# The first batch's inner prelude moved into the second batch's attention heads, nine of its units ahead in the scan, and a feed-forward tile every three units

## The chip, the cores and the metric

The kernel runs on one core of one Trainium2 chip. The core's engines work side by side, each through its own list of instructions in order, and meet at semaphores: TensorE (PE) multiplies and transposes matrices into PSUM banks, VectorE (DVE) and ScalarE (ACT) read PSUM and SBUF, GpSimd (POOL) reads SBUF only, SyncE (SP) issues transfers. The metric is device time in microseconds, the median of several runs; lower is better. Before the change: 778.99 us, median of 3 runs (778.28 to 781.51).

## The reference, cut to what matters

Two layers, each with an attention part and a feed-forward part on the same normalised input. The input has 2 batches of 512 rows of 256.

```python
x  = L0_attn_x                                   # (2, 512, 256)
xn = layernorm(x)
x  = x + L0_attn(xn) + L0_ffn(xn)                # 16 heads over chosen keys; 8 experts, 2 each row
xn = layernorm(x)
x  = x + L1_attn(xn) + L1_ffn(xn)

def L1_attn(x):                                  # a state space scan, 256 channels, 16 states
    xp = x @ W_x                                 # 64 columns for the step, 16 for B, 16 for C
    dt = softplus(xp[..., :64] @ W_dt + b_dt)
    A  = -exp(A_log)
    # for each t:  h = exp(dt_t * A) * h + dt_t * x_t * B_t ;  y_t = sum over states of h * C_t
    return y + x * D_skip

def L1_ffn(x):                                   # 256 -> 1024 -> 256
    h = silu(x @ w_gate) * (x @ w_up)
    # of each group of four values the two largest in magnitude stay, the others become 0
    return sparsify_2to4(h) @ w_down
```

## The kernel before, in words

The program is a row of blocks; at the end of a block all engines wait for one another. Only the last two matter here.

**The attention block** works through 32 heads, 16 of batch 0 and 16 of batch 1. `heads` calls a function `step(h, ...)` on PE, ACT and DVE; step h does the first half of head h+1 (projecting its query, scores), the middle of head h (turning the weights) and the end of head h-1 (weighing values, output matrix). Inside a batch, seven pairs of steps run in a hardware loop. PE projects the query into PSUM bank 0; ACT copies it (`query`), DVE takes the rest. `turned` on ACT and DVE empties the turned weights, `exponential` on ACT and `normalise` on DVE make the softmax of the next head. POOL splits the weights that SP loads into a high and a low part, and adds the experts' results, which it gathered into `xn` and a second buffer `y_pick`; at its end it splits the inner layer's weights w_x and w_dt.

**The inner block** is the second layer. It has a prelude for each batch: the norm (statistics, `norm_root` with Sqrt, `norm_scale`), turning the normalised rows, `x_hi` and `x_lo`, projecting with w_x, turning B and C into rows (`crow`), the steps `dt` by softplus (`absolute`, `softened` with Exp and Ln, `positive`), and turning the steps to get `xdt`, step times input.

Then comes a loop of 32 units, written out. A unit p is one state n of one batch b, given by the list `UNITS`; the first two are of batch 0 (`LEAD = 2`) and then the batches alternate. For a unit, `scale_inputs` on ACT and POOL multiplies `xdt` by B (two row tiles each), `feed` on PE turns the result into banks DB and DB+1, `decay` on ACT makes exp(dt A), `scan` on DVE runs the recurrence, `turn_state` on PE turns the states into banks HB and HB+1, `add_state` on DVE adds half of them times C to `acc`, and for the other half `scale_state` on ACT multiplies and `add_state` on POOL adds into `own`. The lists of the engines are shifted against each other: in loop step p, PE feeds unit p+1 and turns the states of p, DVE scans p and adds p-1, ACT scales the inputs of p+2 and the states of p-1, POOL the same.

Into the loop is set the feed-forward of eight tiles of 128 rows. A tile passes `gate` and `up` (PE, two halves each), `silu` (ACT), `product` (DVE), `magnitude` (ACT), `compare` (DVE, six comparisons of pairs), `count` (PE), `keep` (DVE), `turn_hidden` (PE), `turned` (ACT: four copies, a rounded and a full one for each half), `lo_parts` (POOL: the difference of the two), `down` (PE) and `residual` (DVE). Before the change a tile takes four units (`NW = 4`), and the first tiles begin in the prelude.

The waits that tie the loop together are these:

```python
feed(p, k):        pe.wait_ge(s_scan, 2 * (p - 1) + k + 1)    # unit p-1 scanned: the bank is free
turn_state(p, 1):  pe.wait_ge(hc_ready, 2 * p)                # ACT has scaled the states of p-1
down(i, half):     pe.wait_ge(ht_lo, i + 1)                   # POOL has made the low part
product(i, m):     dve.wait_ge(ht_ps, 2 * i - 2)              # tile i-2 turned: f_hid is free
turned(i, m):      act.wait_ge(ht_ps, 2 * i + m + 1)          # PE has turned this half
```

ACT computes Exp, Silu, Sqrt and Ln from tables, of which it holds one set at a time; the program loads another set where a function needs it (ACT_TABLE_LOAD).

Of the kernel before, what the change touches and what calls it, by code (L numbers as in the profile page):

```python
# [66 lines left out]
def two_layers(nc, x, wq_idx, wk_idx, w_iw, wq, wk, wv, wo, w_router, e_weights,  # L67
# [30 lines left out]
    with ExitStack() as top:  # L98
# [843 lines left out]
        a_ready = sem("m_a_ready")  # L942
        with ExitStack() as c:
# [15 lines left out]
            y_pick = (xn, s("y_pick", [P, NT, D]))  # L959
            pT_h = s("pT_h", [P, 2, TB, S], F32R)  # L960
            pT_l = s("pT_l", [P, 2, TB, S], F32R)
            zero = s("zero", [P, S])
# [37 lines left out]
            def heads(eng, step):  # L1000
# [6 lines left out]
                for b in range(NB):  # L1007
                    with eng.Fori(0, H // 2 - 1) as i:
                        step(i * 2 + (b * H + 1), 1, b, b, b)
                        step(i * 2 + (b * H + 2), 0, b, b, b)  # L1010
# [8 lines left out]
            with nc.Block() as block:  # L1019
                @block.sync  # L1020
                def _(sp):
# [21 lines left out]
                    for b in range(NB):  # L1043
                        for i in range(0 if b else 1, H // 2):
# [8 lines left out]
                            elif n == PIECES:  # L1053
# [10 lines left out]
                def _(pool):  # L1064
# [61 lines left out]
                    for j in range(NT):  # L1126
                        split(FETCH + j)
                        pool.wait_ge(y_in, 16 * NT * PICKS)
                        for m in range(PICKS):
# [5 lines left out]
                                                ALU.add))  # L1135
                    assert n[0] == Y_STEPS * NT
# [4 lines left out]
                    pool.wait_ge(wx_in, 16)  # L1141
                    split_hi(pool, w_xh[:, :, :], w_xs[:, :, :]).then_inc(wx_split, 1)
                    pool.wait_ge(wx_split, 1)
                    pool.tensor_tensor(w_xl[:, :, :], w_xs[:, :, :], w_xh[:, :, :].bitcast(F32),
                                       ALU.subtract).then_inc(wx_split, 1)
                    pool.wait_ge(wd_in, 16)
                    split_hi(pool, w_dh[:, :], w_ds[:, :]).then_inc(wd_split, 1)
                    pool.wait_ge(wd_split, 1)
                    pool.tensor_tensor(w_dl[:, :], w_ds[:, :], w_dh[:, :].bitcast(F32),
                                       ALU.subtract).then_inc(wd_split, 1)  # L1150

                @block.tensor
                def _(pe):
# [3 lines left out]
                    def clear_output():  # L1157

                        pe.wait_ge(s_zero, 1)
                        for m in range(TB // 2):  # L1160
                            pe.matmul(ps[:, WO0 + m, :], ident[:, :], zero[:, :], start=True, stop=False,
                                      skip_group_check=True)

                    def project(h, u, b):
                        pe.wait_ge(wq_ready, h + 1)
# [43 lines left out]
                    def step(h, u, before, now, after):  # L1209
# [15 lines left out]
                        if now is not None:  # L1225
                            turn(h, u, 3)
                        if before is not None:
# [13 lines left out]
                def _(act):  # L1241
# [16 lines left out]

                    def weighed(h, u):
# [3 lines left out]
                    def step(h, u, before, now, after):  # L1263
# [10 lines left out]
                        if now is not None:  # L1274
                            turned(h, u, 2)
                            turned(h, u, 3)
                        if after is not None:
# [788 lines left out]
```

## Time and profile before

| what | before |
|---|---|
| median of 3 runs | 778.99 us |
| the profiled execution | 774.52 us |
| its span, first to last instruction | 772.9 us |
| PE busy | 692.4 us (90%) |
| DVE busy | 584.3 us (76%) |
| ACT busy | 442.3 us (57%) |
| POOL busy | 302.9 us (39%) |
| mean granted clock of PE | 0.963 |

The span is the time from the first to the last instruction of one profiled execution. A share of busy time is a mean over stages that differ; what bounds a stage is read in that stage. In the rows further down, a timeline row has the start in us from the span's start, the duration in us, the engine, the line of the kernel, the operation, what it writes and reads, the shapes and how many instructions in a row are taken together (x4); in brackets the idle time of the engine just before it and what ended it. Durations of PE overlap, since its matmuls are pipelined: the time that a matmul takes of the engine is the distance to the next one's start. PEclk is the clock that was granted to PE, as a share of full speed.

### The profile page before, as it was taken

How to read it: one execution, taken by the hardware profiler on the slowest of the kernel's cores; microseconds unless marked ns; L12 is line 12 of the kernel's file. 1: busy time of each engine (PE TensorE's matmuls, PEld its weight loads, DVE VectorE, ACT ScalarE, POOL GpSimd, SP SyncE). 2: the span in 40 equal slices, each digit the busy share in tenths (PEclk: the TensorE clock that was granted, in tenths of full speed). 3: DMA queues.
4: the chain of work that ended last, by engine and by line, in shares of the span. 5: the costliest groups of instructions: out<-in, count | busy, mean ns of one | idle time of the engine just before them, and what ended most of it. 6: DMA issues, size and time to landing. Idle time of an engine off the chain costs nothing. (4 is left out here: it accounts for less than half of the span.)

```text
span 772.9 us, 14096 instructions
## 1 busy us (share of the span) xinstructions
PE 692.4 (90%) x3926; PEld 566.5 (73%) x3935; DVE 584.3 (76%) x1385; ACT 442.3 (57%) x994; POOL 302.9 (39%) x466
## 2 busy tenths in 40 slices
PE   3899999699999979999999899999775698989876
PEld 2788888366666657888888788888653487878765
DVE  6389998655555538888888789888842599989897
ACT  2276666322222226555665466666537698998973
POOL 6011174300100115666665454522140056555555
PEclk9999999899999999999999999999976799999999
DMA  7343363011111112222111111200000000000001
GB/s 246 103 158 129 128 240 127 21 42 41 51 45 41 40 56 77 68 68 68 55 55 49 35 54 41 57 27 27 0 1 0 1 1 1 2 1 1 1 1 55
DMA packets 34971, 42.80 MB, mean 55 GB/s; under 512 B 4721, under 2 KB 31153, under 8 KB 33905
## 3 DMA queue, kind: packets, MB, share of 16 engines
q1 hardware_dynamic: 32336, 35.21, 14.4%
q0 software_dynamic: 2592, 7.08, 2.7%
q8 instruction: 20, 0.33, 0.2%
q14 instruction: 23, 0.18, 0.1%
HBM read 33.10 MB, written 9.18 MB: 55 GB/s over the span
## 5 line engine op out<-in xcount | busy, mean ns | idle before, releaser
L1255 ACT ACTIVATE sc<-sc,nmax 128x128 f32<-128x128 f32 (+3 forms) x128 | 71.5, 559 | 48.0 <-DVE nmax L1304 47.9
L807 PE MATMUL ps<-ew,xT 128*128 x184 | 84.3, 602 | 0.7 <-ACT xT L840 0.4
L1923 DVE TENSOR_TENSOR_SCAN hs<-da,ps 128x512 f32<-128x512 f32 x64 | 74.8, 1203 | 0.0
L1248 ACT ACTIVATE pT_h<-ps 128x128 fp32r<-128x128 f32 (+3 forms) x128 | 55.0, 429 | 18.3 <-PE ps L1186 15.6
L1304 DVE CUSTOM_DVE_ANT_0 sc<-ps,index 128x128 f32<-128x128 f32 (+3 forms) x128 | 61.8, 485 | 4.5 <-PE ps L59 0.8
L64 POOL TENSOR_SCALAR wq_h<-wq_raw 128x256 fp32r<-128x256 f32 x48 | 19.9, 415 | 113.6 <-PE ps L59 63.2
L1318 DVE TENSOR_TENSOR pT_l<-ps,pT_h 128x128 fp32r<-128x128 f32 (+3 forms) x128 | 61.8, 485 | 3.3 <-ACT pT_h L1248 0.9
L1313 DVE TENSOR_SCALAR sc<-sc,rrec 128x128 f32<-128x128 f32 (+3 forms) x128 | 60.8, 475 | 4.6
L589 DVE SCALAR_TENSOR_TENSOR index<-irelu,small,index 128x128 f32<-128x128 f32 (+3 forms) x128 | 63.4, 553 | 0.8
L57 PE MATMUL ps<-xnT_h,wq_h 128*128 128x512 f32 x128 | 54.3, 424 | 8.6 <-POOL wq_l L437 3.8
L771 POOL DMA_DIRECT2D y_scratch<-e_y x22 | 12.0, 546 | 123.3 <-DVE e_y L870 123.3
L807 PEld LDWEIGHTS ps<-ew,xT 128*128 128x128 f32 x184 | 33.7, 193 | 35.1 <-issue 35.1
L565 ACT ACTIVATE irelu<-ps 128x128 f32<-128x128 f32 (+3 forms) x128 | 51.9, 437 | 11.2 <-PE ps L59 6.6
L1186 PE MATMUL ps<-ident,sc 128*128 128x128 f32 x320 | 56.7, 276 | 0.7 <-DVE sc L1313 0.6
L1679 PE MATMUL ps<-ident,xbt 128*128 128x128 f32 x256 | 40.0, 281 | 13.9 <-DVE hs L1923 13.9
L59 PE MATMUL ps<-xnT_h,wq_l 128*128 128x512 f32 x128 | 51.0, 398 | 0.0
L58 PE MATMUL ps<-xnT_l,wq_h 128*128 128x512 f32 x128 | 50.9, 398 | 0.0
L840 ACT ACTIVATE xT<-ps 128x256 f32<-128x256 f32 x23 | 8.8, 383 | 68.2 <-PE ps L797 68.2
L57 PE MATMUL ps<-kT_h,qT_h 128*128 128x128 f32 (+3 forms) x128 | 44.3, 346 | 2.8 <-DVE qT_l L1296 2.6
L817 PEld LDWEIGHTS ps<-ew,e_hT 128*128 128x128 f32 x184 | 34.9, 190 | 15.1 <-issue 11.5
L1679 PEld LDWEIGHTS ps<-ident,xbt 128*128 128x128 f32 x256 | 30.7, 144 | 20.6 <-issue 15.5
L817 PE MATMUL ps<-ew,e_hT 128*128 x184 | 43.6, 380 | 0.8 <-ACT e_hT L850 0.8
(249 smaller groups left out, 2171.3 us busy)
## 6 DMA issues: line engine op xcount, KB each, us to landing
ew<-in_L_experts SPq DMA_DIRECT2D x8, 1536.0 KB
wq_raw<-in_L_attn_wq SPq DMA_DIRECT2D x32, 128.0 KB, 2.2
wo_raw<-in_L_attn_wo SPq DMA_DIRECT2D x32, 128.0 KB, 2.2
slots_scratch<-zero_row SPq DMA_DIRECT2D x1, 2944.0 KB, 10.7
xg<-slots_scratch SPq DMA_DIRECT2D x23, 128.0 KB, 2.0
y_scratch<-e_y POOLq DMA_DIRECT2D x22, 128.0 KB, 2.0
wq_raw<-in_L_attn_wq_idx SPq DMA_DIRECT2D x16, 128.0 KB, 2.1
xg<-in_L_mlp SPq DMA_DIRECT2D x8, 256.0 KB, 2.8
```

The costliest lines, as they stand in the source:

```text
L57: pe.matmul(out, w_hi, x_hi, start=start, stop=False, **kw)
L589: dve.scalar_tensor_tensor(index[:, j, 0:width(j)], relu[:, j % NR, 0:width(j)], small[:, j, bass.ds(h, 1)], index[:, j, 0:width(j)], ALU. ...
L807: last = pe.matmul(ps[:, bank, :], xT[:, u, k, :], ewf[:, bass.ds(e * WE + (at + k * HE), HE)], start=k == 0, stop=k == KD - 1)
L817: last = pe.matmul(ps[:, 6 + u, 0:D], hT[:, u, c, :], ewf[:, bass.ds(e * WE + (DN0 + c * D), D)], start=c == 0, stop=c == HC - 1)
L1186: last = pe.transpose(ps[:, PT0 + j % 2, n * P:(n + 1) * P], pr[:, u, j, n * P:(n + 1) * P], ident[:, :])
L1248: act.activation(pT_h[:, u, 0:j + 1, j * P:(j + 1) * P], ps[:, PT0 + j % 2, 0:width(j)].rearrange("p (c t) -> p c t", t=P), ACT.Copy).then ...
L1255: act.activation(pr[:, u, j, 0:width(j)], sc[:, u, j, 0:width(j)], ACT.Exp, bias=nmax[:, u, j:j + 1], scale=-1.0, accum_out=rowsum[:, u, j ...
L1304: dve.tensor_tensor_reduce(sc[:, u, j, 0:width(j)], ps[:, S0 + j % 2, 0:width(j)], index[:, b * TB + j, 0:width(j)], -SCALE, 3e38, ALU.add ...
L1313: dve.tensor_scalar(pr[:, u, j, 0:width(j)], pr[:, u, j, 0:width(j)], rrec[:, u, j:j + 1], None, ALU.mult).then_inc(pr_ready, 1)
L1318: dve.tensor_tensor(pT_l[:, u, 0:j + 1, j * P:(j + 1) * P], ps[:, PT0 + j % 2, 0:width(j)].rearrange("p (c t) -> p c t", t=P), pT_h[:, u, ...
L1679: last = pe.transpose(ps[:, DB + k, m * P:(m + 1) * P], xbt[:, p % RB, m, k * P:(k + 1) * P], ident[:, :])
L1923: dve.tensor_tensor_scan(hs[:, p % RH, k, :], da[:, p % RD, k, :], ps[:, DB + k, :], 0.0, ALU.mult, ALU.add).then_inc(s_scan, 1)
```

## The change

- The waits and buffers of the prelude (`crow`, `dt`, `xdt` and the rest) and its functions move up, in front of both blocks, and get the batch as an argument. `dt` shares its place with the second `y_pick`.
- Batch 0's prelude is cut into pieces, and steps 17 to 30 of the heads (`H + 1` to `H + 14`) each get one, on PE, ACT and DVE. All its results in PSUM go to bank 0. The hardware loop of batch 1 is written out for this.
- The weights w_x and w_dt and the small inputs are loaded in the second turn of SP's loop in place of the thirteenth, and POOL splits the weights behind the first gathered tile in place of its end.
- In the inner block `LEAD` is 9: units 0 to 8 are of batch 0. Batch 1's prelude stands in loop steps 0 to 6.
- The feed-forward starts a tile every three units (`APART = 3`); `stage(p, r)` gives the tile that is in its r-th unit.
- Of the four row tiles of a unit's inputs ACT scales one and POOL three; `lo_parts` becomes two halves, `lo_part`.

```diff
+        XT = ((0, 0), (2, 3))
+        XP = (0, 2)
+        CT = (0, 3)
+        DT = ((0, 0), (2, 3))
...
+                    if b + 1 < NB:
+                        with eng.Fori(0, H // 2 - 1) as i:
+                            step(i * 2 + (b * H + 1), 1, b, b, b)
+                            step(i * 2 + (b * H + 2), 0, b, b, b)
+                    else:
+                        for i in range(H // 2 - 1):
+                            step(i * 2 + (b * H + 1), 1, b, b, b)
+                            step(i * 2 + (b * H + 2), 0, b, b, b)
...
+                    def inner(h):
+                        if h == H + 2:
+                            norm_root(act, 0, norm2)
+                        elif h in (H + 3, H + 4):
+                            x_hi(act, 0, h - H - 3)
+                        elif h == H + 5:
+                            projected_hi(act, 0)
+                        elif h == H + 6:
+                            rows_of(act, 0)
+                        elif h in (H + 7, H + 8):
+                            absolute(act, 0, h - H - 7)
+                        elif h == H + 9:
+                            softened_log(act, 0)
+                        elif h == H + 13:
+                            act.wait_ge(al_in, 32)
+                            act.activation(a_neg[:, :, :], a_neg[:, :, :], ACT.Exp).then_inc(s_a, 1)
...
                         if now is not None:
                             turned(h, u, 2)
                             turned(h, u, 3)
+                        if isinstance(h, int):
+                            inner(h)
                         if after is not None:
                             exponential(h + 1, v, 0)
...
-            LEAD = 2
+            LEAD = 9
+            APART = 3
...
+            def stage(p, r):
+
+                t, rest = divmod(p - r, APART)
+                return t if rest == 0 and 0 <= t < NT else None
...
                         if p > 0:
                             add_state(p - 1)
-                        if p % NW == 1:
-                            lo_parts(p // NW)
+                        if p == 1:
+                            skip(1)
+                        if stage(p, 9) is not None:
+                            for m in range(2):
+                                lo_part(stage(p, 9), m)
...
+                            feed(p + 1, 1)
+                        if stage(p, 6) is not None:
+                            count(stage(p, 6), 0)
+                        if stage(p, 7) is not None:
+                            count(stage(p, 7), 1)
                         turn_state(p, 1)
                         turn_state(p, 0)
...
+                        if stage(p, 9) is not None:
+                            down(stage(p, 9), 0)
+                        if stage(p, 10) is not None:
+                            down(stage(p, 10), 1)
+                        if stage(p, 3) is not None:
+                            up(stage(p, 3), 1)
+                        if stage(p, 0) is not None:
+                            gate(stage(p, 0), 0)
+                        if stage(p, 1) is not None:
+                            up(stage(p, 1), 0)
+                        if stage(p, 2) is not None:
+                            gate(stage(p, 2), 1)
+                        if stage(p, 8) is not None:
+                            turn_hidden(stage(p, 8), 0)
+                            turn_hidden(stage(p, 8), 1)
...
+                        if stage(p, 9) is not None:
+                            turned(stage(p, 9), 0)
+                            turned(stage(p, 9), 1)
+                        if stage(p, 3) is not None:
+                            silu(stage(p, 3), 1)
+                        if stage(p, 5) is not None:
+                            magnitude(stage(p, 5), 1)
                         if p + 2 < NU:
                             scale_inputs(p + 2)
+                        if stage(p, 1) is not None:
+                            silu(stage(p, 1), 0)
+                        if stage(p, 4) is not None:
+                            magnitude(stage(p, 4), 0)
                         if p > 0:
                             scale_state(p - 1)
```

On DVE a unit's list is now scan, residual, state addition, product, comparison, keep.

How the rows stand on ScalarE in the middle of the scan, around the four copies of a turned tile (`kT_h` and `xn` take them; `sil` is silu's result, `xbt` the scaled inputs, `xg` and `wq_raw` the scaled states, `f_mag` the magnitudes, `da` the decays). Before:

```order
L1797 ACTIVATE xbt<-index,crow 128x256 x2
L1808 ACTIVATE xg<-ps,crow 128x256 x2
L1822 ACTIVATE f_mag<-f_hid 128x512
L1830 ACTIVATE kT_h<-ps 128x512
L1830 ACTIVATE xn<-ps 128x512
L1830 ACTIVATE kT_h<-ps 128x512
L1830 ACTIVATE xn<-ps 128x512
L1815 ACTIVATE sil<-ps 128x512
L1797 ACTIVATE xbt<-index,crow 128x256 x2
L1808 ACTIVATE wq_raw<-ps,crow 128x256 x2
```

Now, at the same place:

```order
L1879 ACTIVATE da<-dt,a_neg 128x512 x4
L1923 ACTIVATE kT_h<-ps 128x512
L1923 ACTIVATE xn<-ps 128x512
L1923 ACTIVATE kT_h<-ps 128x512
L1923 ACTIVATE xn<-ps 128x512
L1908 ACT_TABLE_LOAD
L1908 ACTIVATE sil<-ps 128x512
L1890 ACTIVATE xbt<-index,crow 128x256
L1901 ACTIVATE xg<-ps,crow 128x256 x2
L1890 ACTIVATE xbt<-index,crow 128x256
L1908 ACTIVATE sil<-ps 128x512
```

The copies stood behind a unit's state scaling; now they stand ahead of it, and a table load and a silu come between.

On GpSimd, around the low part of a turned tile (`kT_l`; `own` is the state addition). Before:

```order
L1515 TENSOR_SCALAR xbt<-index,crow 128x256 x2
L1524 TENSOR_TENSOR own<-own,xg 128x512
L1531 TENSOR_TENSOR kT_l<-xn,kT_h 128x1024
L1515 TENSOR_SCALAR xbt<-index,crow 128x256 x2
L1524 TENSOR_TENSOR own<-own,wq_raw 128x512
```

Now:

```order
L1692 TENSOR_SCALAR xbt<-index,crow 128x256 x3
L1701 TENSOR_TENSOR own<-own,xg 128x512
L1692 TENSOR_SCALAR xbt<-index,crow 128x256 x3
L1701 TENSOR_TENSOR own<-own,wq_raw 128x512
L1709 TENSOR_TENSOR kT_l<-xn,kT_h 128x512 x2
```

The low part still stands behind the state addition, in two halves, with three scaled inputs a unit where there were two.

On ScalarE in the heads of batch 1, between the last turned weights of a head (`pT_h`) and the first exponential of the next (`sc,rowsum`). Before:

```order
L1248 ACTIVATE pT_h<-ps 128x3x128
L1248 ACTIVATE pT_h<-ps 128x4x128
L1254 ISA
L1255 ACTIVATE sc,rowsum<-sc,nmax 128x128
L1254 REGISTER_ALU
L1255 ACTIVATE sc,rowsum<-sc,nmax 128x256
```

Now, in step 25 (`H + 9`):

```order
L1412 ACTIVATE pT_h<-ps 128x3x128
L1412 ACTIVATE pT_h<-ps 128x4x128
L1035 ACTIVATE index<-index 128x1024
L1037 ACT_TABLE_LOAD
L1037 ACTIVATE index<-index 128x1024
L1419 ACT_TABLE_LOAD
L1419 ACTIVATE sc,rowsum<-sc,nmax 128x128
```

The Exp and the Ln of batch 0's steps (`index` is their place) stand there now, with two table loads; the loop's register instructions are gone.

## Rows read from the trace of the kernel before

**Rows 1.** Windows of the inner block; us, busy of PE, PEld, DVE, ACT, POOL, clock.

```profile
560.80:613.20 52.40, 31.88 (x119) 22.92 (x121) 21.26 (x40) 30.68 (x43) 11.68 (x16) 0.70 0.00 1
613.20:772.90 159.70, 138.73 (x962) 122.28 (x968) 143.89 (x201) 131.46 (x252) 87.12 (x96) 0.95 0.02 8
```

**Rows 2.** Timeline of TensorE through one feed-forward tile of the scan.

```profile
653.73 0.47 PE L57 MATMUL ps<-fw_h,xnT_h 128*128 128x512 f32 x1
...
655.21 0.60 PE L1679 MATMUL ps<-ident,xbt 128*128 128x128 f32 x4
655.64 0.60 PE L1629 MATMUL ps<-ident,f_hid 128*128 128x128 f32 x4
656.08 0.60 PE L1679 MATMUL ps<-ident,xbt 128*128 128x128 f32 x4
656.51 1.04 PE L1693 MATMUL ps<-ident,hs 128*128 128x128 f32 x8
657.31 0.48 PE L57 MATMUL ps<-fw_h,xnT_h 128*128 128x512 f32 x1
...
664.91 0.36 PE L57 MATMUL ps<-fw_h,kT_h 128*128 128x256 f32 x1
...
666.42 0.39 PE L57 MATMUL ps<-fw_h,xnT_h 128*128 128x512 f32 x1
```

**Rows 3.** Timeline of VectorE in the scan: one tile, and a later comparison.

```profile
658.64 0.85 DVE L1938 SCALAR_TENSOR_TENSOR acc<-ps,crow,acc 128x256 f32<-128x256 f32 x2
659.41 1.89 DVE L1956 TENSOR_TENSOR index<-f_mag 128x768 bf16<-128x768 f32 x3
661.21 2.32 DVE L1923 TENSOR_TENSOR_SCAN hs<-da,ps 128x512 f32<-128x512 f32 x2
...
664.22 0.68 DVE L1947 TENSOR_TENSOR f_hid<-sil,ps 128x512 f32<-128x512 f32 x1
...
677.22 4.99 DVE L1956 TENSOR_TENSOR index<-f_mag 128x768 bf16<-128x768 f32 x3
```

**Rows 4.** Timeline of ScalarE in the same tile.

```profile
658.40 0.60 ACT L1830 ACTIVATE kT_h<-ps 128x512 fp32r<-128x512 f32 x1
658.88 0.60 ACT L1830 ACTIVATE xn<-ps 128x512 f32<-128x512 f32 x1
...
660.84 0.61 ACT L1815 ACTIVATE sil<-ps 128x512 f32<-128x512 f32 x1
661.31 0.92 ACT L1797 ACTIVATE xbt<-index,crow 128x256 f32<-128x256 f32 x2
662.11 0.85 ACT L1808 ACTIVATE wq_raw<-ps,crow 128x256 f32<-128x256 f32 x2
662.98 1.28 ACT L1783 ACT_TABLE_LOAD   x1
```

**Rows 5.** Timeline of GpSimd beside the later comparison.

```profile
677.00 1.28 POOL L1524 TENSOR_TENSOR own<-own,xg 128x512 f32<-128x512 f32 x1
679.43 2.50 POOL L1531 TENSOR_TENSOR kT_l<-xn,kT_h 128x1024 fp32r<-128x1024 f32 x1 [1.15 <-ACT xn L1830]
```

**Rows 6.** Timeline of TensorE behind that comparison.

```profile
683.49 0.63 PE L1679 MATMUL ps<-ident,xbt 128*128 128x128 f32 x4 [2.56 <-DVE hs L1923]
...
685.75 1.91 PE L1693 MATMUL ps<-ident,hs 128*128 128x128 f32 x8
```

**Rows 7.** Timeline of one attention head, VectorE and TensorE.

```profile
474.41 0.29 DVE L1313 TENSOR_SCALAR sc<-sc,rrec 128x128 f32<-128x128 f32 x1
...
475.59 0.27 PE L1186 MATMUL ps<-ident,sc 128*128 128x128 f32 x1
...
477.93 0.69 DVE L1296 TENSOR_TENSOR qT_l<-ps,qT_h 128x512 fp32r<-128x512 f32 x1 [0.72 <-ACT qT_h L1244]
```

**Rows 8.** Timeline of the prelude: operations that move.

```profile
560.80 1.40 DVE L131 BATCH_NORM_STATS2 stats<-acc 128x6 f32<-128x256 f32 x4 [0.32 <-PEq L1019]
...
586.54 1.06 ACT L1774 ACTIVATE index<-index 128x1024 f32<-128x1024 f32 x1
...
587.70 1.23 DVE L1908 TENSOR_TENSOR dt<-dt,index 128x1024 f32<-128x1024 f32 x1 [4.14 <-ACT index L1774]
```

**Rows 9.** Timeline of VectorE: the last addition of the span.

```profile
769.65 0.69 DVE L1982 TENSOR_TENSOR acc<-acc,own 128x512 f32<-128x512 f32 x1 [0.51 <-POOL own L1524]
```

More of the change, by code:

```diff
@@ new lines, in project_inner, with turn_bc @@
+        def project_inner(pe, b):
+            pe.wait_ge(wx_split, 2)
+            pe.wait_ge(xt_lo, 2 * b + 2)
+            for k in range(KD):
+                last = matmul3(pe, ps[0:XR, XP[b], :], w_xh[:, k, :], w_xl[:, k, :],
+                               xnT_h[:, k, b * S:(b + 1) * S], xnT_l[:, k, b * S:(b + 1) * S],
+                               k == 0, k == KD - 1)
+            last.then_inc(xp_ps, 1)
+        def turn_bc(pe, b):
+            pe.wait_ge(s_bc, b + 1)
+            for m in range(TB):
+                last = pe.transpose(ps[:, CT[b], 2 * NS * m:2 * NS * (m + 1)],
+                                    bc[b][R:XR, m * P:(m + 1) * P], ident[R:XR, R:XR])
+            last.then_inc(c_ps, 1)
@@ new lines, in steps_of, with turn_steps @@
+        def steps_of(pe, b, k):
+            pe.wait_ge(wd_split, 2)
+            pe.wait_ge(dl_lo, b + 1)
+            pe.wait_ge(c_ready, b + 1)
+            matmul3(pe, ps[:, DT[b][k], :], w_dh[:, k * P:(k + 1) * P],
+                    w_dl[:, k * P:(k + 1) * P], dl_h[:, b * S:(b + 1) * S],
+                    dl_l[:, b * S:(b + 1) * S], True, True).then_inc(dt_ps, 1)
+        def turn_steps(pe, b, g):
+            pe.wait_ge(s_dt, b + 1)
+            for m in range(2):
+                for k in range(CH):
+                    last = pe.transpose(
+                        ps[:, XT[b][g], (2 * m + k) * P:(2 * m + k + 1) * P],
+                        dt[:, b, k, (2 * g + m) * P:(2 * g + m + 1) * P], ident[:, :])
+            last.then_inc(dtt_ps, 1)
@@ L1740, in _ @@
-                        if r % 2 == 1 and t + 2 < NT:
-                            up(t + 2, r // 2)
+                        if p == 0:
+                            for g in range(2):
+                                turn_rows(pe, 1, g)
+                        if p == 1:
+                            project_inner(pe, 1)
+                        if p == 2:
+                            turn_bc(pe, 1)
+                        if p == 3:
+                            for k in range(CH):
+                                steps_of(pe, 1, k)
@@ L1876, in _ @@
-                        if r >= 2 and t + 1 < NT:
-                            ahead = NW * (t + 1) + 2 * (r - 2)
-                            decay(ahead)
-                            decay(ahead + 1)
-                        if r == 3 and t + 2 < NT:
-                            magnitude(t + 2, 0)
+                        if p % APART == 1 and p + 2 < NU:
+                            decay(p + 2)
+                        if p % APART == 2:
+                            for ahead in range(p + 2, min(NU, p + 4)):
+                                decay(ahead)
```

489 lines of the change are left out of this document (212 added, 277 removed).

## The prediction

> **What bounds the kernel now.** I read the busy times by stage first, then the timeline of one feed-forward tile of the scan on each engine, then one attention head. In [rows 1] the inner layer is two stretches: a prelude of 52.4 us with every engine under two thirds busy and a granted clock of 0.70 (a mean of 2.4 GHz, 1.0, and 1.2 GHz, 0.5), and a scan stage of 159.7 us in which DVE works 143.9, PE 138.7 and ACT 131.5. In the scan stage the order is a lock-step: PE may feed unit p+1 only when DVE has scanned unit p (one pair of banks), and may turn the states of unit p only when ACT has read those of unit p-1 (`turn_state` waits for `hc_ready`). The reader should see in [rows 2] that PE stands back to back through a tile, in [rows 3] that DVE does so too, and that now and then one comparison takes 4.99 us in place of 1.89, behind which PE idles 2.56 us and then runs at half pace [rows 6]. In the heads [rows 7] DVE waits 0.72 us for the next query, which PE makes: PE is the later one there, with little between them.
>
> **The change, part by part.** The profiled execution took 774.52 us for a span of 772.9, so 1.6 lies around the span; the median of the three timed runs, 778.99, is 4.5 above it. I add up the span and carry the difference over.
>
> *Attention, batch 1.* Fourteen of its heads get a piece of the prelude. PE's share is 16 transposes (0.11 each, as four take 0.43 to 0.44 in [rows 2]), four small ones and 12 matmuls of 512 columns (1.48 for six): about 5.3 us. PE has the least slack there, so that is the lower end. On ACT and DVE the piece stands between the last turned tile and the next head's first exponential and normalisation. That normalisation ends at 474.70 and PE uses it at 475.59, so 0.9 us of delay is free [rows 7]; beyond it PE stalls. The pieces that PE begins with transposes or matmuls delay PE itself as much as the others and cost about PE's share less 0.2 each: 3.8 in all. The rest is stall: the statistics, 1.40 for the first four operations [rows 8] and five small ones behind, cost 1.1; the square root brings two table loads of 1.28 [rows 4] and the four scalings, 2.0; Exp and Ln (1.06 each [rows 8]) with a load between and one behind make 4.7 on ACT, of which 0.8 is free, 3.9; the sum of 1.23 [rows 8] costs 0.6, A's exponential 0.1. Together 3.8 + 7.7 = 11.5 us. Upper end 16, if none of the slack is there. What goes from the end of this stage (normalisation of batch 0) and what comes to its start (five loads on SP's queue, the inner weights' split on POOL) I set at nothing, about 1 us each way. The loop of batch 1 written out adds no work; below nothing by 2 at most.
>
> *Prelude and the first nine units.* The 52.4 us go. The scan starts almost at once, but batch 1's prelude and the ramp of the feed-forward stand in units 0 to 8. PE's own work there is nine units of 1.67 (two feeds of 0.43, eight state turns 0.80 [rows 2]), the first feed, eleven gate and up halves of 1.48, and 8.0 of inner pieces, counts and turns: 40 us. Behind the start it waits about 5 (inputs scaled, and the norm of batch 1, whose Sqrt costs two loads), and then for ACT, whose state scaling stands in each unit behind a silu with its load, behind the projected rows, and in unit 4 behind Exp, Ln and three loads (2 x 1.06 + 3 x 1.28 = 6.0, some of it beside PE's next feed): 2.0, 0.2, 2.3, 5.5, 1.0, 1.8, 0.8, 1.0 for units 1 to 8, 14.6 in all. 59 us; lower end 45 without ACT's waits, upper end 68.
>
> *A tile every three units.* This decides. PE turns the hidden tile at the end of one unit; call its end G. ACT's next unit begins with the four copies of that tile, then loads Silu's table, then silu, one scaled input, and only then the state scaling that PE and POOL wait for. From G: four copies at 0.48, the first 0.2 ahead of G (1.7), load (3.1 with gaps), silu (3.6), input (4.0), two state scalings (4.9) [rows 4]. POOL's order puts its state addition, 1.28, ahead of the tile's low part, half of 2.50 [rows 5]: 6.2, then 7.45, and with the hop to PE 7.5. PE meanwhile has two feeds, the counts and a state turn, then `down` waits. From 7.5: down 1.51 (twelve matmuls, [rows 2]), up 1.48, gate 1.48. Next unit: silu, magnitude and state scaling hold the turn until 2.1; then 0.80, down 1.51, up 1.48: 5.9. Third unit: 0.87 + 0.80 + 1.48 + 0.87 = 4.0. Sum 7.5 + 4.5 + 5.9 + 4.0 = 21.9 us for three units. PE's own work in them is 16.2 (counts at 0.7, two matmuls like gate's and two like down's), so 5.7 is waiting. In before the copies stand behind the state scaling and down comes a unit later, so the same chain had room.
>
> DVE does not come later than this: it holds product and comparison until G (the product waits for the turned tile two before it, whose half of `f_hid` it overwrites), then 0.6 + 1.8 + scan 2.2 [rows 3] end by G + 4.9, the feed and count follow by 6.1 and the turn by 6.9, before 7.5. So the comparison's stalls have 0.6 us of cover.
>
> Units 9 to 23 are five such rounds: 109.5. Then gates and ups fall away: units 24 to 26 take 7.5 + 3.0 + 3.8 + 2.9 = 17.2; without silu and its load the chain is 5.7 for units 27 to 29, 5.7 + 1.5 + 3.8 + 2.6 = 13.6; the last two and the closing additions 11.1. Behind the last addition (769.65 + 0.69) the span ends 2.6 later [rows 9], which stays. So the block takes 59 + 109.5 + 41.9 + 2.6 = 213.0, against 212.1 for both stretches of before: at full clock the removed prelude is given back whole.
>
> *Clock.* Each round leaves PE idle for some 3.8 us from G, waiting for the scan's first half behind product and comparison. After an idle of 2.56 the eight turns that took 1.04 took 1.91 [rows 6]. In the round that delays counts and turns by about 1, of which 0.6 is covered; in the ramp at 0.70 as in [rows 1] it is up to 9. Between 0 and 12 in all; I take 5, nearer the covered case.
>
> *One rule weighed.* In [rows 3, 5] the comparison that begins 0.2 us after a POOL addition takes 3.1 us longer than the other and ends when POOL's 2.50 us operation has ended. The Trainium skill, SBUF — State Buffer, section "SBUF: two separate sides", says that a DVE operation with two SBUF inputs and a GpSimd operation that reads SBUF take turns at one shared port pair, whole instructions at a time; this trace agrees, 4.99 against 1.89. By that rule POOL's 96 scaled inputs, where there were 64, are a danger to all eight comparisons. By the order above POOL has scaled its inputs and waits for ACT when the comparison runs, so I count 0; by the other reading it is the third rival.
>
> Sum: 772.9 + 11.5 + (213.0 - 212.1) + 5 = 790.3; with 1.6 around it 791.9, against 774.52: +17.4. On the median 778.99 that is **796 us**, slower.
>
> **Rivals.** *A, faster:* the chain through ACT and POOL does not close, because they run ahead, and PE alone sets the round. For it: PE back to back in [rows 2], DVE and ACT both given less per unit. Against it: the copies cannot start before G, and ACT's list has them, a load, a silu and an input ahead of the state scaling. Then five rounds take 16.2 each, 29 less, the last units 5 less and the clock's 5 go: 790.3 - 39 = 751.3, on the median 757. It decides from a round under about 18.5 us. *B, no change:* attention hides all but PE's share (5.3) and the ramp costs 52: 790.3 - 6.2 - 7 = 777.1 with clock loss, 772.1 without, on the median 778 to 783. For it: 0.72 us of DVE slack in each head. Against it: the Ln step alone is 4.7 on ACT. *C, slower still:* comparisons collide with POOL's inputs and the low clock follows each wait: eight times 3.1 less 0.6, 20 us: on the median 816. For it: [rows 3] and [rows 6]. Against it: POOL's order.
>
> **How the numbers follow.** Forecast 0.56, A 0.14, B 0.10, C 0.20. The forecast's own range, from its bounds of attention (8 to 16), ramp (52 to 66) and clock (0 to 12), is 785 to 808. 8 in 10 needs part of B and A below and of C above: 768 to 814. Half a per cent, 3.9 us, is what a measurement of this kernel can tell from no change: faster 0.14, same 0.10, slower 0.76.
>
> **What would show it.** Right: the first scan within 3 us of the last block's start; scan starts of three units 21 to 24 us apart in the middle, with PE idle ahead of the first `down` matmul and its releaser POOL's `kT_l`, and ahead of a state turn with releaser ACT; the heads of batch 1 some 8 to 16 us longer in all, most in the head with Ln; a block of 205 to 225 us. Wrong: rounds of 16 to 18 us with PE back to back (A), or comparisons of 4 to 5 us in every round (C).

## The result and the profile after

The changed kernel takes 808.17 us, median of 4 runs (806.63 to 810.55), against 778.63 of the kernel before in the same comparison: 1.039 times as long, 95% interval 1.036 to 1.043. It is slower by 29.5 us; 17 were forecast. Its profiled execution took 807.14 us, with a span of 805.5 against 772.9, 32.6 more.

The windows of the changed kernel answer to [rows 1]: batch 1's heads up to the inner block, the block's ramp, its five rounds of three units, and the rest with the taper (us, busy time of each engine with its instructions, granted clock, share of the DMA engines, GB/s):

```profile
440.00:579.60 139.60, 127.49 (x815) 112.35 (x813) 114.43 (x343) 84.31 (x218) 45.41 (x73) 0.98 0.10 28
579.60:641.60 62.00, 47.18 (x266) 38.58 (x266) 43.18 (x67) 51.52 (x82) 37.14 (x52) 0.89 0.00 1
641.60:757.40 115.80, 93.38 (x561) 78.74 (x560) 71.85 (x111) 70.11 (x126) 52.39 (x70) 0.88 0.02 5
757.40:805.50 48.10, 32.55 (x231) 28.00 (x230) 34.91 (x54) 25.94 (x51) 25.59 (x30) 0.92 0.04 13
```

The block begins at 579.60, before at 560.80: 18.8 of the 32.6 us come ahead of it, where 11.5 were forecast. The block takes 225.9 against 212.1, 13.8 more; 0.9 and a clock term of 5 were forecast. In the rounds no engine is busy for more than 93.4 of 115.8 us, and the clock is 0.88: the lock-step of before has become a chain of waits.

One round of the changed kernel, all engines, from the tile's turn (G is its end, 688.40: the last of eight transposes 0.11 apart); it answers to [rows 2 to 5]:

```profile
687.53 1.04 PE L1760 MATMUL ps<-ident,f_hid 128*128 128x128 f32 x8
688.71 0.69 DVE L1999 TENSOR_TENSOR f_hid<-sil,ps 128x512 f32<-128x512 f32 x1 [4.08 <-PE ps L1760]
689.31 1.89 DVE L2009 TENSOR_TENSOR index<-f_mag 128x768 bf16<-128x768 f32 x3
691.12 2.32 DVE L1975 TENSOR_TENSOR_SCAN hs<-da,ps 128x512 f32<-128x512 f32 x2
692.44 0.83 ACT L1901 ACTIVATE xg<-ps,crow 128x256 f32<-128x256 f32 x2
692.48 2.14 PE L1810 MATMUL ps<-ident,xbt 128*128 128x128 f32 x8 [3.91 <-DVE hs L1975]
693.35 1.27 POOL L1701 TENSOR_TENSOR own<-own,xg 128x512 f32<-128x512 f32 x1 [5.82 <-ACT xg L1901]
694.40 0.64 PE L1778 MATMUL ps<-index,plus 128*128 128x512 bf16 x1
694.58 2.49 POOL L1709 TENSOR_TENSOR kT_l<-xn,kT_h 128x512 fp32r<-128x512 f32 x2
695.68 1.92 PE L1824 MATMUL ps<-ident,hs 128*128 128x128 f32 x8
697.25 0.56 PE L57 MATMUL ps<-fw_h,kT_h 128*128 128x256 f32 x1
```

Both chains are there as the prediction drew them. POOL's first half of the low part ends at 694.58 + 1.25 = 695.83, G + 7.4 (forecast 7.45). The scan ends at G + 5.0 (forecast 4.9). But `down` starts at 697.25, G + 8.85, not 7.5; in the five rounds it starts at G + 7.96 to 8.85, each time straight behind the state turn and 0.5 to 1.4 us after POOL's half is ready. `down` waits for POOL only twice, in the taper; the first time:

```profile
782.51 0.39 PE L57 MATMUL ps<-fw_h,kT_h 128*128 128x256 f32 x1 [0.79 <-POOL kT_l L1709]
```

Behind the 3.91 us of idle time PE runs at half pace: the counts take 1.28 (694.40 to 695.68), in the next unit 0.65; the state turn takes 1.57 in place of 0.80 [rows 2]. The trace alone doesn't tell whether the held product or the copies' chain is to blame, nor what the clock costs.

In the heads of batch 1 the largest steps are those of the norm's root and of Ln. First the changed kernel's root, on ACT, DVE, POOL and PE:

```profile
454.10 1.28 ACT L142 ACT_TABLE_LOAD   x1
455.62 1.28 ACT L1419 ACT_TABLE_LOAD   x1
455.80 0.73 POOL L1203 TENSOR_TENSOR wo_l<-wo_raw,wo_h 128x256 fp32r<-128x256 f32 x1
455.85 3.43 DVE L151 TENSOR_SCALAR xn<-acc,mv,rstd 128x256 f32<-128x256 f32 x4
457.37 1.26 POOL L1233 TENSOR_TENSOR fw_l<-xg,fw_h 128x512 fp32r<-128x512 f32 x1
459.84 0.48 PE L1348 MATMUL ps<-ident,sc 128*128 128x128 f32 x1 [3.50 <-DVE sc L1493]
```

and the same four scalings of the kernel before, at the end of its attention, with POOL idle:

```profile
557.68 1.38 DVE L151 TENSOR_SCALAR xn<-acc,mv,rstd 128x256 f32<-128x256 f32 x4
```

The scalings take 3.43 in place of 1.38 while POOL splits weights, and PE idles 3.50. The head with Ln, ACT and PE:

```profile
520.14 1.28 ACT L1037 ACT_TABLE_LOAD   x1
521.43 1.06 ACT L1037 ACTIVATE index<-index 128x1024 f32<-128x1024 f32 x1
522.51 1.28 ACT L1419 ACT_TABLE_LOAD   x1
524.87 0.47 PE L1348 MATMUL ps<-ident,sc 128*128 128x128 f32 x1 [3.41 <-DVE sc L1493]
525.57 0.63 PE L58 MATMUL ps<-xnT_l,wq_h 128*128 128x512 f32 x1
526.00 0.63 PE L59 MATMUL ps<-xnT_h,wq_l 128*128 128x512 f32 x1
```

Here too the matmuls behind the idle time are 0.43 apart, in the kernel before 0.23.

### The profile page after: what moved, and what is told of

It is laid out like the page before. It is cut to its first block and busy times, and to the rows that moved or that the text cites. A ratio compares the mean times of both kernels' runs of the same rounds, so it can differ in the third digit from the quotient of the medians.

```text
span 805.5 us, 13760 instructions
## 1 busy us (share of the span) xinstructions
PE 704.8 (88%) x3934; PEld 574.0 (71%) x3935; DVE 576.4 (72%) x1385; ACT 437.1 (54%) x968; POOL 319.3 (40%) x506
## 5 line engine op out<-in xcount | busy, mean ns | idle before, releaser
L1810 PE MATMUL ps<-ident,xbt 128*128 128x128 f32 x256 | 41.7, 307 | 32.2 <-DVE hs L1975 28.7
L1810 PEld LDWEIGHTS ps<-ident,xbt 128*128 128x128 f32 x256 | 32.8, 157 | 40.5 <-issue 32.6
L1824 PE MATMUL ps<-ident,hs 128*128 128x128 f32 x256 | 40.0, 306 | 14.6 <-ACT wq_raw L1901 8.3
L1692 POOL TENSOR_SCALAR xbt<-index,crow 128x256 f32<-128x256 f32 x96 | 47.4, 513 | 12.2 <-POOLq L1148 12.2
L1348 PEld LDWEIGHTS ps<-ident,sc 128*128 128x128 f32 x320 | 38.2, 142 | 18.5 <-DVE sc L1493 11.8
```

The source lines that it names most:

```text
L1348: last = pe.transpose(ps[:, PT0 + j % 2, n * P:(n + 1) * P], pr[:, u, j, n * P:(n + 1) * P], ident[:, :])
L1810: last = pe.transpose(ps[:, DB + k, m * P:(m + 1) * P], xbt[:, p % RB, m, k * P:(k + 1) * P], ident[:, :])
```

## The experiments

Two theories were set against each other for the round. H: the product that DVE holds until G, with comparison and scan behind it, decides. C: the copies' chain through ACT and POOL decides, as the prediction says (not its rival C), and the rest is the low clock behind the wait, wherever the wait is.

**e1, the product behind the scan.**

```diff
                         scan(p)
+                        if stage(p, 3) is not None:
+                            product(stage(p, 3), 0)
...
-                        if stage(p, 2) is not None:
-                            product(stage(p, 2), 0)
```

> VectorE's first-half product of a tile stands behind the next unit's scan, so that scan and comparison are not held until the hidden tile is turned (G). Changed kernel: 808.2 us, rounds of 23.15 us, first down at G + 8.85. Theory H (the held product sets the round, the copies' chain through ScalarE and GpSimd has 1.4 us to spare): the 3.9 us idle of TensorE ahead of its feed goes, down starts at G + 7.4 to 7.6, now released by GpSimd, the round falls to 21.5 to 22.0, the time by 5 to 9 us to 799 to 803. Theory C (the copies' chain sets the round and the rest is the low clock behind the wait, which stays wherever the wait is): the wait only moves from the feed to the down, round 22.8 to 23.2, time 806 to 809.

Measured: 809.06 us (803.74 to 813.79), 1.040 of before (1.034 to 1.045): nothing gained. One round on PE, with G at 692.74 + 0.87 = 693.61, and the window 641:738:

```profile
695.02 0.66 PE L1810 MATMUL ps<-ident,xbt 128*128 128x128 f32 x4 [0.40 <-DVE hs L1975]
698.62 1.13 PE L1824 MATMUL ps<-ident,hs 128*128 128x128 f32 x8 [2.30 <-ACT xg L1901]
701.11 0.58 PE L57 MATMUL ps<-fw_h,kT_h 128*128 128x256 f32 x1 [1.35 <-POOL kT_l L1709]
701.70 0.41 PE L59 MATMUL ps<-fw_h,kT_l 128*128 128x256 f32 x1
641.00:738.00 97.00, 76.87 (x440) 64.15 (x445) 61.23 (x89) 56.67 (x103) 45.52 (x56) 0.86 0.00 1
```

The feed hardly waits (0.40), and `down` starts at G + 7.5, released by POOL: the prediction's chain to a tenth. But the wait only moved, as C says, to the state turn (2.30) and to `down` (1.35), and the low clock with it: the matmuls of `down` are 0.21 apart in place of 0.12, the clock is 0.86, and a round takes 24.1 us ((740.72 - 668.43) / 3 between scans), 0.9 more than the changed kernel's 23.2 and longer than either theory said. The first nine units fell by 5 (57.1 between the scans of units 0 and 9, against 62.2), and the two nearly cancel.

**e2, the copies behind the state scaling.**

```diff
                     def down(i, half):
+                        pe.wait_ge(ht_cp, 4 * i + 4)
...
-                        if stage(p, 9) is not None:
-                            turned(stage(p, 9), 0)
-                            turned(stage(p, 9), 1)
...
                             scale_state(p - 1)
+                        if stage(p, 9) is not None:
+                            turned(stage(p, 9), 0)
+                            turned(stage(p, 9), 1)
```

> ScalarE's four copies of the turned tile stand behind silu, scaled input and state scaling, which need nothing from the turned tile; the first down half also waits for all four copies. Theory H (the held product sets the round): scan, feed and turn come as late as before, so the time stays within 2 us of the changed kernel's 808.2. Theory C (the copies' chain sets the round): state scaling and GpSimd's own addition are done by G, low part at about G + 2, first down at G + 4 or earlier, rounds of 18 to 20 us, time 785 to 798.

Measured: 812.65 us (812.52 to 816.07), 1.048 (1.043 to 1.053), 2.4 us above H's forecast and far from C's. DVE, POOL and PE behind G (690.62 + 0.87 = 691.49):

```profile
692.40 2.96 DVE L2010 TENSOR_TENSOR index<-f_mag 128x768 bf16<-128x768 f32 x3
693.49 1.59 POOL L1701 TENSOR_TENSOR own<-own,xg 128x512 f32<-128x512 f32 x1 [2.84 <-ACT xg L1902]
696.63 2.13 PE L1811 MATMUL ps<-ident,xbt 128*128 128x128 f32 x8 [4.97 <-DVE hs L1976]
```

Theory C by itself falls: without the copies' chain the wait stays, on the held product. And it grew, as POOL is now no longer idle while DVE compares: the comparison takes 2.96 in place of 1.89 and POOL's addition 1.59 in place of 1.27. That is the collision of the prediction's rival C, which the changed kernel's order had kept away. In e1 a comparison takes 2.98 too (689.75 to 692.73), but it ends there ahead of G.

**e3, both edits**, the diffs of e1 and e2 together.

> Both edits: the product behind the scan, and the copies behind the state scaling. Theory H and theory C agree that with both chains away TensorE has little to wait for in a round: 16.2 us of its own work and at most 2.5 of waits, rounds of 16.5 to 19, so 21 to 33 us less in five rounds and some 3 to 6 less in the taper: 770 to 784 us. If the time falls by less than the sum of the two single edits plus 10 us, a third chain is in the way (candidates: silu and magnitude ahead of the state turn in the next unit), and rounds stay above 20.

Measured: 786.05 us (782.45 to 788.47), 1.012 (1.007 to 1.018); 22 less than the changed kernel, though each edit alone gave nothing. Rounds are 19.3 us ((720.08 - 662.05) / 3), longer than the 19 expected at most, and so is the time. PE behind G = 681.88:

```profile
684.91 0.38 PE L1778 MATMUL ps<-index,plus 128*128 128x512 bf16 x1 [0.93 <-ACT xn L1924]
686.52 0.36 PE L57 MATMUL ps<-fw_h,kT_h 128*128 128x256 f32 x1
641.00:738.00 97.00, 85.92 (x555) 72.73 (x559) 73.77 (x109) 69.42 (x125) 57.03 (x71) 0.96 0.01 4
```

`down` starts at G + 4.6, the clock is 0.96. So neither theory is right alone: two chains end within a microsecond and a half of each other, and taking one away leaves the other. What is left is the wait of the counts for the copies and comparisons of 2.98 beside POOL.

**e12, the waits filled.** e1 with transposes of the identity into a bank that nobody reads; they compute nothing.

```diff
+                    def fill(p, times):
+                        if stage(p, 9) is not None:
+                            pe.wait_ge(ht_cp, 4 * stage(p, 9) + 4)
+                            for n in range(times):
+                                pe.transpose(ps[:, HT + 1, 0:P], ident[:, :], ident[:, :])
...
+                        fill(p, 18)
                         turn_state(p, 1)
                         turn_state(p, 0)
+                        fill(p, 10)
```

> The first edit (product behind the scan, 809.1 us, rounds of 24.1 us with the first down at G + 7.3), and 28 transposes of the identity into a bank that nobody reads, 18 between the counts and the state turn and 10 between the state turn and down, where TensorE waited 2.3 and 1.35 us in each round. They compute nothing; only TensorE is no longer idle there. Theory K (the low clock behind the wait is what the round lost against the forecast's 21.9): granted clock 0.95 and more in the rounds in place of 0.86, down, up and gate at full pace, rounds of 21.4 to 22.2, the time 9 to 14 us less, 795 to 800. Rival (the waits themselves set the round and the clock costs nothing on the path): rounds of 24, and the time within 3 us of 809 or longer, as 28 transposes of 0.11 us are added to each.

Measured: 802.35 us (801.70 to 803.32), 1.032 (1.030 to 1.034). PE in a round, and the window 640:738:

```profile
686.05 2.13 PE L1833 MATMUL ps<-ident 128*128 128x128 f32 x18
688.48 1.06 PE L1824 MATMUL ps<-ident,hs 128*128 128x128 f32 x8 [0.30 <-ACT xg L1909]
690.98 0.39 PE L57 MATMUL ps<-fw_h,kT_h 128*128 128x256 f32 x1 [0.34 <-POOL kT_l L1709]
691.33 0.28 PE L59 MATMUL ps<-fw_h,kT_l 128*128 128x256 f32 x1
640.00:738.00 98.00, 89.38 (x630) 76.53 (x630) 67.84 (x99) 61.32 (x110) 51.44 (x62) 1.00 0.00 1
```

The clock is 1.00 and a round takes 21.8 us ((726.06 - 660.75) / 3), the forecast's 21.9. The releasers are those of e1; only the pace of what follows changed. So the clock costs 2.3 us in each round of e1. The time fell by 6.7, less than the 9 expected: from unit 24's scan to the end it took 4.7 more (50.7 against 45.9), where the transposes stand too; that they cause it is not shown.

**e4, the pieces of batch 0's prelude one head later**, with every H + n of them made H + n + 1:

```diff
-                        if h == H + 2:
+                        if h == H + 3:
                             norm_root(act, 0, norm2)
```

> Each piece of the first batch's inner prelude stands one attention head later. In the changed kernel the head with the norm's square root and four scalings cost 5.2 us where 2.0 was predicted; VectorE's four scalings took 3.43 us beside GpSimd's split of feed-forward weights, 1.38 in the kernel before without it. Theory of sharing (the scalings wait for GpSimd's operations): moved away from the split the step costs about 3, time 2 to 3 us less, 805 to 806. Rival (the two table loads and the order on ScalarE cost it, wherever it stands): step still about 5, time 808 within 1.5. A later head may also meet another GpSimd operation, then nothing changes and the scalings show it.

Measured: 807.10 us (805.76 to 808.19), 1.039 (1.035 to 1.043), as the rival has it (808 within 1.5); but executions of one kernel differ by more than the 2 to 3 us in question. In the trace the scalings meet less of POOL's work and the wait shrinks:

```profile
466.28 1.82 DVE L151 TENSOR_SCALAR xn<-acc,mv,rstd 128x256 f32<-128x256 f32 x4
468.55 0.33 PE L1348 MATMUL ps<-ident,sc 128*128 128x128 f32 x1 [1.76 <-DVE sc L1493]
```

The table follows the heads by the start of ACT's copy of each head's weighed values, as a difference to the first profile of the kernel before. It gives what each step adds, in us:

```
step                            forecast  changed   e4    e8   e11 | e7   before again
start of the first head             0       2.5     2.1   3.5   0.5 | 2.3   1.5
9th to 10th copy (POOL's split)     0       1.5     1.5   1.5   0.0 | 1.5   0.0
change of batch                     0      -0.2     1.4   1.4  -0.2 | 1.6   1.4
statistics                         1.1      1.1     1.6   1.1   1.6 |
root and scalings                  2.0      5.2     2.6   4.2   2.5 |
rows, projections, steps           3.8      3.4     3.8   3.4   3.9 |
Exp and Ln                         3.9      5.0     5.2   1.0   3.2 |
sum and A                          0.7      0.8     0.8   0.9   0.9 |
```

In e11 Exp stands in the head ahead of Ln's, among the pieces. With the root a head later its step costs 2.6, half: standing beside POOL's split cost the other half, PE's longer wait (3.50 against 1.76) and the slow matmuls behind it.

**e8, no tables.**

```diff
-            act.activation(soft[b], soft[b], ACT.Ln, bias=1.0).then_inc(s_soft, 1)
+            act.activation(soft[b], soft[b], ACT.Exp if b == 0 else ACT.Ln, bias=1.0).then_inc(s_soft, 1)
```

The Sqrt of batch 0's norm is replaced likewise. The kernel leaves out the right values of that norm and of those steps.

> The changed kernel with Exp in place of the first batch's square root and Ln, so that no table is loaded for them in the attention heads (left out: the right values of the first batch's norm and softened steps). Four loads of 1.28 us are gone. Theory P (each load in a head is on the path in full): the root's head 2.6 us shorter than 5.2, the Ln head 2.6 shorter than 5.0, 5 us in all, 802 to 804 against 808.2. Rival H (a head has about 0.8 us of slack, as the prediction took it, and VectorE's and TensorE's shares make the rest): 1 to 3 us in all, 805 to 808.

Measured: 804.49 us (803.09 to 805.54), 1.033 (1.030 to 1.037), 3.7 less, between the two forecasts. In the table the sum, 5.0, is P's; the parts are not: the root's step lost 1.0 and that of Ln 4.0, more than its two loads of 1.28. PE behind the pieces of Ln:

```profile
524.14 0.33 PE L1349 MATMUL ps<-ident,sc 128*128 128x128 f32 x1 [0.71 <-DVE sc L1494]
524.55 0.39 PE L58 MATMUL ps<-xnT_l,wq_h 128*128 128x512 f32 x1
524.78 0.39 PE L59 MATMUL ps<-xnT_h,wq_l 128*128 128x512 f32 x1
```

ACT's piece is 2.1 us without the loads, the idle time on PE falls from 3.41 to 0.71, and with it goes the slow projection behind (six matmuls 0.23 apart in place of 0.43, 1.2 us). At the root the scalings, still beside POOL, keep PE waiting anyway:

```profile
457.93 2.40 DVE L152 TENSOR_SCALAR xn<-acc,mv,rstd 128x256 f32<-128x256 f32 x4
461.67 0.33 PE L1349 MATMUL ps<-ident,sc 128*128 128x128 f32 x1 [2.44 <-DVE sc L1494]
```

**e5, the tables under a wait.** On top of e4, the root, and Exp and Ln in two heads, stand ahead of the copy of the weighed values, and a one-column Exp behind root and Ln brings the table back.

```diff
                             turned(h, u, 1)
+                        if isinstance(h, int):
+                            tables(h)
```

> On top of the pieces one head later: ScalarE's square root, and the Exp and Ln of the softened steps (now in two heads), stand ahead of the copy of the weighed values, where ScalarE waits 2.6 us for TensorE in each head, and a one-column Exp behind the root and behind Ln brings the table back there too. Theory W (the two table steps cost what of them stands behind that wait): the root's head 0 to 1 us longer in place of 2.6, the Ln head 1 to 2 in place of 5.1, 5 us less in all, 800 to 804 us. Rival L (these heads are longer because of VectorE's and TensorE's share, not of the table loads): the heads stay as long, 806 to 808.

Measured: 807.89 us (805.49 to 808.46), 1.038 (1.034 to 1.042): nothing. The expectation was misread from the profile: the 2.6 us were the sum over five heads, 0.52 in each, so there was no wait to hide under. In the trace the two steps around the root cost more than in e4 (6.0 against 4.3 with the statistics), those from Ln on less (5.0 against 6.0).

**e7, the kernel before with the early loads and the early split alone**, and **e10, the kernel before again**. In e7 the split stands in POOL's loop over the rows, as in the changed kernel, and the loads here:

```diff
-                            elif n == PIECES:
+                            if n == 1:
                                 sp.dma_start(w_xs[:, :, :], w_x.rearrange("(k p) n -> p k n", p=P))\
```

> The kernel before with one part of the change alone: the five loads of the inner weights at the second pair of heads, and their split on GpSimd behind the first row of the expert sums, in place of both behind the last feed-forward piece. In the changed kernel the heads of batch 0 came 2.0 us later at the first and 1.5 us more from the ninth on. Theory S (loads and split cost this): heads 0 to 8 later by 0 to 2, from the ninth by 1.5 more, given back in part at the end of attention, where the split is gone: 778 to 781 us against 776.9. Rival U (the written-out loop or chance costs it): heads within 0.5 us of the kernel before, 776 to 778.

> The kernel before, unchanged, for a second profile of it. The first profiled execution took 774.5 us, 3.9 less than its median of 778.4. Theory V (executions of one kernel differ by some us in attention): its heads come 1 to 6 us later than in the first profile and its span is 773 to 779, so that 2 to 5 us of the 7 that attention seems to cost over the forecast are chance of that first profile. Rival: its heads agree within 0.5 us, and the 3.5 us more in the heads of batch 0 belong to the early loads and split.

Measured: e7 779.37 us (778.25 to 782.86), 1.002 (1.000 to 1.004); e10's profiled execution 777.08, span 775.5. The table has both. The 1.5 us at the ninth head come with the early split, in e7 as in the changed kernel, and in neither profile of the kernel before. The start of the heads differs from execution to execution (1.5 in e10, 4.9 in e1's profile), and so does a step of 1.4 to 1.6 at the change of batch. POOL's rows of the changed kernel show the split ahead of the next query weight's:

```profile
375.35 0.35 POOL L64 TENSOR_SCALAR w_xh<-w_xs 128x192 fp32r<-128x192 f32 x1
376.84 0.73 POOL L1275 TENSOR_TENSOR w_dl<-w_ds,w_dh 64x256 fp32r<-64x256 f32 x1
377.54 0.40 POOL L64 TENSOR_SCALAR wq_h<-wq_raw 128x256 fp32r<-128x256 f32 x1
```

**e6, e9 and e11, the edits together.** e6 is e3 with e5's attention. e9 is e6 with the root back at e4's place and, in the block, batch 1's Ln behind the state scaling. e11 is e9 and also splits the inner weights in two parts, behind the third and the sixth row of the expert sums:

```diff
-                        if j > 0:
-                            continue
-                        pool.wait_ge(wx_in, 16)
+                        if j == 2:
+                            pool.wait_ge(wx_in, 16)
...
-                        pool.wait_ge(wd_in, 16)
+                        if j == 5:
+                            pool.wait_ge(wd_in, 16)
```

> Product behind the scan, copies behind the state scaling, pieces one head later, tables under the wait. If the gains add up (22 to 25 us in the inner block, about 2 from the later pieces, about 5 from the tables): 776 to 780 us, against 776.9 of the kernel before: no difference that can be told. If they don't add up (the block's gain is lost because it starts in another state): above 783.

> All edits of e6, but the root stands where the changed kernel has it in its step, behind the turned tiles (only a head later), and in the inner block the second batch's Ln stands behind the state scaling of unit 3, so that the turn of unit 4 is not held 5.3 us by it. If root and Ln cost what stands ahead of the next wait: 2 to 3 us less in attention and 1 to 4 in the first nine units: 775 to 778 against 780.9 of e6 and 778.4 of the kernel before. If the ramp is bound by ScalarE's total work there (51 us busy of 62), the Ln only moves its wait to a later unit: 778 to 780.

> All edits of e9; GpSimd splits the inner weights not at once behind the first row of the expert sums but in two parts, behind the third and the sixth. In every kernel with the early split the heads are 1.4 to 1.8 us later from the ninth head on, and in neither profile of the kernel before. Theory S (the four operations of the split, 2.2 us, stand ahead of the next query weight's): the step at the ninth head goes, and two smaller ones, 0 to 0.8 us each, come at about the 13th and the 19th; time 777 to 778.8 against 778.8 of e9. Rival (loads or the code of the loop cause it): the step stays at the ninth head.

Measured: e6 780.88 us (778.19 to 784.60), 1.004 (1.002 to 1.006), between its two forecasts; e9 778.76 (776.35 to 783.91), 1.001 (0.999 to 1.003); e11 776.93 (772.45 to 781.00), 0.999 (0.997 to 1.002). In e11 the step at the ninth head is gone and 0.6 stands at the 13th. The Ln moved in e9 gave nothing: from unit 0's scan to unit 9's it is 56.2 us, in e6 56.4, as the second reading of its expectation has it. The rounds of e6 and e11 take 18.8 us. e11 gives all of the 30 us back and can't be told from the kernel before: its block takes 197.6 us (573.2 to 770.8) in place of 212.1, and ahead of it the heads give 12.4 of that away (573.2 against 560.8). No run keeps a tile every four units with the rest of the change, so what the closer tiles are worth by themselves is not measured.

## Why the prediction was right, and where it was not

*The direction, and both chains of the round:* right. A tile every three units made rounds that PE cannot cover: the low part is ready at G + 7.4, the scan ends at G + 5.0, PE idles 3.9 us from G (forecast 3.8).

*Which chain ends last:* wrong. The prediction let `down` wait for POOL at 7.5, with feed, counts and turn done by 6.9. In the rounds of the changed kernel `down` followed those at G + 7.96 to 8.85 and never waited for POOL. At full pace the order would be the forecast's: from the scan's end at 693.44, half a feed, counts and turn (0.43, 0.65, 0.80) give an estimate of G + 6.9. POOL's chain decided in e1 and e12, where the held product was gone, and in the taper. The 21.8 us of e12, so near the 21.9, are a round of e1's order with the clock kept up; for the changed kernel's own order no run shows a round at full clock.

*The clock* was the term that did it, and was sized too small: 5 in all, with bounds 0 to 12. By the rows the second half of the feed loses some 0.5 us, the counts 0.6 and the turn 0.8, 1.9 where the prediction let them lose about 1; less the 0.6 of cover that is 1.3, G + 8.85 in place of 7.5. The first half of `down` loses 0.6 more. In all the changed kernel's rounds take 115.8 against 109.5, its ramp 62.0 against 59, its taper 45.4 against 41.9, the tail 2.7 against 2.6: 12.9 more. For ramp and taper no run separated the clock from the waits.

*Its signs.* The first scan came 2.4 us behind the last block's start, the rounds took 22.2 to 23.7 us, and the heads of batch 1 were 15 us longer, as said. PE idle ahead of `down` for POOL did not come in the rounds, the root's head cost as much as the one with Ln (5.2 and 5.0), and the block of 225.9 us lies just above 225. The median of 808.17 lies at the upper edge of 785 to 808, a range narrower than its three bounds add up to (780.5 to 814.5).

*Attention:* 11.5 forecast. The steps of the changed kernel in the table sum to 16.8 from the first to the last head; the other 2.0 of the 18.8 us lie in where the first head starts, which differs from profile to profile (1.5 in e10, -0.9 in e9, 4.9 in e1). The pieces of PE (3.4 for 3.8), the statistics and the last sum were right. Three terms were not: root and scalings, 5.2 for 2.0, half of it beside POOL (e4); Exp and Ln, 5.0 for 3.9, as the slow clock behind PE's wait was left out there (e8); and POOL's early split, set at nothing and costing 1.5 (e7, e11). In e11, with the edits for these, the block still starts 12.4 us later than before.

For the scalings the row shows 3.43 us beside POOL's operations and 1.38 without. The Trainium skill, SBUF — State Buffer, section "SBUF: two separate sides", names beside DVE operations with two SBUF inputs also those in a mode that uses both ports. The Trainium skill, VectorE: DVE Perf Modes, section "What auto-detection actually checks", puts operations with a single source and a destination in SBUF there, if their outermost sizes are even or equal. These rows fit that, as the scaling has one tensor as source and 256 columns; which port it waited at no row shows. The prediction weighed the rule for the comparisons alone.

*Rivals.* The collision of C stayed away in the changed kernel (its comparisons took 1.89 to 2.08) for the reason given, POOL idle; e1, e2 and e3 took that idle time away and it came (2.96 to 2.99 in the rounds). A's premise, that ACT and POOL run ahead, needed e3's two edits, and then rounds were 18.8 to 19.3 rather than 16.2. B's 5.3 us of attention were far off.

## What to carry over

When two chains end close together, taking one away shows nothing; try both before a theory is dropped. In these traces a wait of some 2.5 to 5 us on TensorE cost twice, once as itself and once as the half pace of what came behind it, and in e12 work that computes nothing bought the second part back. An operation moved beside another engine's work needs its duration there, not the one that it had alone; and one profile of each kernel leaves some microseconds of chance, which a second profile of the unchanged kernel shows.

## What the runs showed of the hardware

- Four scalings of 128x256 on DVE, 1.38 us alone, took 3.43 beside GpSimd's split of weights, and 1.82 beside one operation of it.
- A row of three comparisons, 1.89 us alone, took 2.96 beside GpSimd's addition, and the addition 1.59 in place of 1.27: both lost.
- Without the two table loads of Ln, TensorE waited 0.71 us in place of 3.41, and the six matmuls behind ran 0.23 us apart in place of 0.43.
- 28 useless transposes a round raised the granted clock from 0.86 to 1.00 and made the round 2.3 us shorter.
